# Differential cross-attention: scores of a whole unit in one group of four row groups, with projections, transposes and evacuations reordered

### What does this kernel compute?

```python
def _L1_xattn_ref(query, key, ...):        # query 16x64x256, key 16x256x256, H=16 heads of 16
    q1, q2 = split_heads(query @ q1_w.T), split_heads(query @ q2_w.T)
    k1, v1 = heads(key @ kv1_w.T)
    k2, _  = heads(key @ kv2_w.T)
    attn1 = softmax(einsum('bhqd,bhkd->bhqk', q1, k1) * SCALE)
    attn2 = softmax(einsum('bhqd,bhkd->bhqk', q2, k2) * SCALE)
    diff_attn = attn1 - (lambda_1 - lambda_2 + 0.1) * attn2
    x = einsum('bhqk,bhkd->bhqd', diff_attn, v1)
    ...
```

### Which lines change?

TensorE makes the scores of a whole unit (four row groups, both maps) in one group into banks 0 to 3, once in two half-steps, after that half-step's projection and transposes and not ahead of them. It waits until the exponentials of the whole unit before are done. VectorE's maxima of both halves wait for that one group. ScalarE evacuates the transposed halves two at a time at even half-steps, ahead of the exponentials, and drains that half-step's projection there too; at odd half-steps the drain stays between the two pairs of exponentials. VectorE's and GpSimd's lists keep their order.

```diff
-            sp.wait_ge(st["l1x"]["s_done"], 2 * UNITS)
+            sp.wait_ge(st["l1x"]["s_done"], UNITS)
...
-                def scores(j):
-
-                    u, hp = divmod(j, 2)
+                def scores(u):
+
                     b, g = divmod(u, C)
-                    wge(pe, s["exp_done"], j - 1)
+                    wge(pe, s["exp_done"], 2 * u)
                     for mp in range(2):
                         pe.wait_ge(s["kv_drained"], order[b, mp] + 1)
-                        for r in (2 * hp, 2 * hp + 1):
+                        for r in range(4):
                             m = score(r, mp, r, mp, g, b)
                     m.then_inc(s["s_done"], 1)
...
                 for j in range(2 * UNITS + 4):
-                    if j < 2 * UNITS:
-                        scores(j)
                     for b, item in kv_half(j):
                         project_kv(b, item)
                     if 0 <= j - 2 < 2 * UNITS:
                         transposes(j - 2)
+                    if j % 2 == 0 and j < 2 * UNITS:
+                        scores(j // 2)
                     if j % 2 == 0 and j >= 4:
                         values(j // 2 - 2)
...
                 for j in range(2 * UNITS + 3):
-                    if j >= 3:
-                        evac(j - 3)
+                    if j % 2 == 0:
+                        for done in (j - 3, j - 2):
+                            if 0 <= done < 2 * UNITS:
+                                evac(done)
+                        for b, item in kv_half(j):
+                            drain_kv(b, item)
                     if j < 2 * UNITS:
                         exps(j, 0)
-                    for b, item in kv_half(j):
-                        drain_kv(b, item)
+                    if j % 2:
+                        for b, item in kv_half(j):
+                            drain_kv(b, item)
                     if j < 2 * UNITS:
                         exps(j, 1)
...
                 def maxes(j):
                     u, hp = divmod(j, 2)
-                    dve.wait_ge(s["s_done"], j + 1)
+                    dve.wait_ge(s["s_done"], j // 2 + 1)
```

### What does the profiler show before the change?

The page is one execution under the profiler, slowest core; times in us unless marked ns, Lnnn a source line. Parts: engine busy times, 40 slices in busy tenths (PEclk is TensorE's granted clock), DMA queues, the critical chain, the costliest instruction groups (busy, mean ns, idle before and its releaser), DMA issues.

```text
span 1057.9 us, 20230 instructions
## 1 busy us (share of the span) xinstructions
PE 844.0 (80%) x7352; PEld 693.8 (66%) x7352; DVE 788.6 (75%) x1774; ACT 577.1 (55%) x1451; POOL 189.8 (18%) x234
## 2 busy tenths in 40 slices
PE   2799998967886359999995379999999724588896
PEld 2488886555564249999994137777777611477775
DVE  5278887697594638888884766888888589599995
ACT  1588884554543137677752247888888500224423
POOL 6000001031040510000035001111111191024324
PEclk9899999979987569999999578999999956689999
DMA  9122320211300146656634000111110500000001
GB/s 368 55 91 92 114 79 1 81 41 63 158 2 11 55 149 239 235 208 211 252 110 122 13 1 1 41 41 41 42 42 21 199 0 0 0 1 0 0 0 41
DMA packets 33073, 85.19 MB, mean 81 GB/s; under 512 B 5720, under 2 KB 15456, under 8 KB 28256
## 3 DMA queue, kind: packets, MB, share of 16 engines
q1 hardware_dynamic: 27376, 75.99, 19.9%
q0 software_dynamic: 1536, 4.20, 1.2%
q10 hardware_dynamic: 4080, 3.93, 1.1%
HBM read 62.61 MB, written 19.40 MB: 78 GB/s over the span
## 4 chain that ended last, share of the span: by engine, by line
PE 58%; DVE 23%; ACT 8%; issue 5%; POOL 3%; DMA 2%; SPq 0%; DVEq 0%; ACTq 0%; POOLq 0%
PE ps L582 22%; PE ps L907 8%; PE ps L614 7%; PE ps L620 4%; PE ps L561 4%; ACT e L1166 3%; PE ps L628 3%; DVE XN L1403 2%; DVE mx L1527 2%; PE ps L571 2%; POOL moe_in L1984 2%; PE ps L760 1%; ACT kts L1105 1%; PE ps L546 1%; DVE big_b L1924 1%
## 5 line engine op out<-in xcount | busy, mean ns | idle before, releaser
L1166 ACT ACTIVATE e<-ps,mx 128x256 f32<-128x256 f32 x256 | 119.0, 476 | 38.8 <-DVE mx L1527 38.6
L614 PE MATMUL ps<-kts,QM 32*128 32x256 f32 x768 | 94.5, 417 | 10.8 <-ACT e L1166 4.5
L1527 DVE TENSOR_REDUCE mx<-ps 128x4 f32<-128x1024 f32 x64 | 78.3, 1224 | 28.8 <-PE ps L614 28.0
L614 PEld LDWEIGHTS ps<-kts,QM 32*128 32x128 f32 x768 | 57.3, 192 | 31.7 <-issue 18.0
L582 PE MATMUL ps<-ctx_hi,kv_hi 128*128 128x256 f32 x192 | 60.9, 317 | 20.8 <-POOL ctx_lo L1950 17.4
L1789 DVE TENSOR_TENSOR w_lo<-big_a,w_hi 128x1024 fp32r<-128x1024 f32 x60 | 73.0, 1223 | 3.8 <-ACT w_hi L1276 3.7
L1276 ACT ACTIVATE w_hi<-big_a 128x1024 fp32r<-128x1024 f32 x60 | 63.2, 1060 | 16.3 <-PE ps L907 16.0
L582 PE MATMUL ps<-xb_hi,w_hi 128*128 128x256 f32 x240 | 69.0, 288 | 3.0 <-DVE xb_lo L1772 1.6
L1307 ACT ACTIVATE gact<-ps,bb1s 128x256 f32<-128x256 f32 x120 | 50.5, 472 | 38.4 <-PE ps L582 21.7
L2024 POOL TENSOR_TENSOR mt_lo<-mt,mt_hi 128x512 fp32r<-128x512 f32 x32 | 44.5, 1422 | 132.4 <-ACT mt L1371 132.4
L582 PE MATMUL ps<-xb_lo,w_hi 128*128 128x256 f32 x240 | 67.6, 281 | 0.0
(11 more groups left out here) (237 smaller groups left out, 2643.9 us busy)
## 6 DMA issues: line engine op xcount, KB each, us to landing
big_a<-in_we SPq DMA_DIRECT2D x30, 1024.0 KB, 6.6
ctxs<-in_ctxT SPq DMA_DIRECT2D x16, 256.0 KB, 2.9
ctx_parts<-ctx_hi SPq DMA_DIRECT2D x16, 256.0 KB, 2.0
ctx_parts<-ctx_lo SPq DMA_DIRECT2D x16, 256.0 KB, 2.7
ctx_hi<-ctx_parts SPq DMA_DIRECT2D x16, 256.0 KB, 2.7
ctx_lo<-ctx_parts SPq DMA_DIRECT2D x16, 256.0 KB, 3.3
moe_in<-big_b SPq DMA_DIRECT2D x1, 3840.0 KB, 18.1
xs<-moe_in SPq DMA_DIRECT2D x15, 256.0 KB, 5.2
```

The costliest lines, as they stand in the source:

```text
L614: return pe.matmul(ps[:, bank, half * SK:(half + 1) * SK], QM[32 * r:32 * r + 32, mp, g, b * 2 * S:(b + 1) * 2 * S], kts[32 * r:32 * r + 3 ...
L1166: i = act.activation((e1, e2)[mp][:, u % 4, r * SK:(r + 1) * SK], ps[:, r, mp * SK:(mp + 1) * SK], ACT.Exp, bias=mx[:, u % 4, n:n + 1], ac ...
L1527: dve.tensor_reduce(mx[:, u % 4, 4 * hp:4 * hp + 4], ps[:, 2 * hp:2 * hp + 2, :].rearrange("p r (m n) -> p (r m) n", m=2), X_AXIS, ALU.max ...
```

### How long did it take before?

| what | value |
|---|---|
| time, median of 3 | 1062.09 us (1058.33 to 1063.11) |
| profiled execution, its span | 1059.75 us, 1057.9 us |
| busy in the span: PE, DVE, ACT, POOL | 844.0, 788.6, 577.1, 189.8 us |
| stage touched | about 637 to 832 us of the span |
| 700 to 720 us: PE, DVE, ACT, POOL busy | 19.33, 16.74, 16.71, 2.39 us |
| 700 to 720 us: granted clock of PE | 1.00 |
| 640 to 820 us: score matmuls (line 614) | 440 records, mean 400 ns; 16 to a unit |
| 640 to 820 us: PE busy in each 20 us | 18.65 to 19.66 us |

### What was predicted before the run?

PE bounds the old kernel at 6.55 us a unit; the change makes a three-engine ring the bound, units of 7.43 and 8.65 us, mean 8.0, adding 47 us over 32 units: 1108 us, range 1086 to 1132.

### Faster or slower?

The kernel now needs 5.6% more time.

The changed kernel took 1119.37 us, median of 4 runs (1113.35 to 1121.88), against 1060.21 us for the kernel before in the same comparison: ratio 1.0557, 95% interval 1.0527 to 1.0587, slower by 59 us.

A forecast was written before the change was run, and what follows sets the result against it.

The forecast's parts named there:

- TensorE's saving: One score group a unit instead of two saves about 1.1 us of PE a unit, 35 us over 32 units, if PE stays the bound.
- The main cause: All four score banks refilled at once, so a unit's scores wait for the previous unit's last exponential: 7.43 us a unit.
- VectorE's place in the ring: VectorE's list keeps the previous half's inverse and combination between the two halves' maxima: 2.57 us from first to second.
- the ring: Chain over three engines: 2.57 us between maxima, 1.25 to exponentials, 2.42 for those, 1.19 to next maxima; 7.43 us a unit.
- The projection ahead of the scores: Every second unit, projection waits for the mid-exponential drain, then transposes and scores: 4.8 us for 3.6 us, about 8.65 us a unit.
- The evacuations: Moved ahead of the exponentials, they fit in ScalarE's wait for scores and maxima and cost nothing.
- The clock: With PE about two thirds busy, a lower granted clock would lengthen the sum; placed in the range's upper part, no size.
- The way to the other side: Maxima and exponentials of both halves overlap across units, PE stays the bound, 35 us return: 1030 us; faster by over 0.5%, 0.07.
- the forecast sum: Mean unit of 8.0 us, 1.5 us over 6.55 us; 32 units give 47 us of loss.

### Why was the prediction right, and where it was thin?

**TensorE's saving.** It was forecast that sixteen score records over four row groups would cost no more than eight over two (1.15 against 1.13 us), which frees about 35 us of TensorE. That held where the clock was full: 1.15 us in the changed kernel too. With the groups that ran slow, the score matmuls were busy 25.3 us less (69.2 us for 94.5 us), and TensorE's whole busy time did not fall (845.2 us for 844.0 us). The saving brought nothing, because TensorE had stopped being the bound: it was busy 15.80 us from 700 to 720 us, where it had been 19.33 us, and the rest was idle time. Over the stage it was busy for about three quarters (182.12 us of the 240 us from 640 to 880 us); the forecast was two thirds. The Trainium skill, in TensorEngine Tiling (Array Packing), section Gotcha 1: PSUM Pressure, says that row tiling raises the pressure on PSUM, since different row tiles write to different banks. It is so in this kernel: row group r writes to bank r, four row groups take all four score banks at once, and none is left to fill while another is read. The trace shows what that costs here: the maxima waited 89.3 us for scores, 28.8 us before.

**The main cause, forecast and shown.** All four score banks are refilled at once, so the scores of a unit wait for the last exponential of the unit before. That wait closes a ring, a chain in which each step waits for the one before and the first for the last: maxima of the first half, maxima of the second, exponentials, scores. The forecast was 7.43 us for it against the 6.55 us that a unit took before. With that wait alone put into the old kernel (one number in a semaphore wait, scores still in groups of eight, all orders as before) the kernel took 1152.15 us against 1061.38 us. With the grouping and its wait alone, and all orders as before, it took 1101.61 us against 1058.44 us, 43 of the 59 us. In the changed kernel the unit without a projection ahead of its scores took 7.41 us where the scores ran at full clock (maxima at 686.40 and 693.81 us).

**VectorE's place in the ring.** It was forecast that 2.57 us pass between the two maxima because the previous half's inverse and combination stand between them. The changed kernel shows 2.48 us, and with the two maxima put side by side it took 1106.75 us and not 1119.37 us, 11 to 13 us less.

**The projection ahead of the scores.** Every second unit was forecast at 8.65 us: TensorE waits for the drain in the middle of the exponentials, then projects, transposes, and only then makes scores. The trace has 8.62 us for it. With that projection put behind the scores the unit took 7.66 us at full clock, and the kernel 1109.47 us, 8 to 10 us less. The forecast counted such a unit in all sixteen batches; the trace shows TensorE waiting for that drain in fourteen.

**The evacuations.** They were forecast to cost nothing ahead of the exponentials. The trace bears it out in two units in a row: the first exponential starts 1.26 and 1.25 us after its maxima start (703.69 after 702.43, 712.05 after 710.80), so ScalarE was waiting for the maxima and not the other way round. No run put back the evacuations alone. But at full clock a batch, which is two units, one with the projection and one without, took 7.66 + 7.42 = 15.08 us with the evacuations moved and the projection behind the scores, and 7.42 + 7.75 = 15.17 us with all orders as before: no cost of the move shows.

**The clock, the term left out of the sum.** A lower granted clock was named as a risk and given no size; it is where the 1119 us measured part from the 1108 us forecast. In the changed kernel TensorE stood idle for 2.15 us ahead of four transposes at 707.86 us; they took 0.79 us for 0.66 us, and the scores behind them 2.09 us for 1.15 us. The granted clock was 1.00 (2.4 GHz) from 707 to 708 us and 0.50 (1.2 GHz) from 709 to 711 us, and the unit took 8.37 us for 7.41 us. Of the 29 groups of scores from 640 to 880 us, 13 took 1.51 us or more. The gap alone does not decide it: of fourteen gaps of 2.14 to 2.40 us ahead of those transposes in the same stretch, three had scores of 1.15 to 1.19 us behind them.

With four matmuls whose result nothing reads filling that idle time the clock was 1.00 in every 20 us from 660 to 860 us, a batch took 16.06 us where 7.43 + 8.65 = 16.08 us had been forecast, and the kernel took 1106.96 us, 48.5 us over the kernel before in that comparison; the forecast sum was 47 us. So the clock was worth 11 to 12 us (59.2 - 48.5 us by the losses over the kernel before, 12.4 us by the plain times), and the sum without it was right to 2 us. The Trainium skill, in TensorE: Matmul & The Clock Gate, section What's actually happening, describes a gate with two states, 2.4 GHz when the array has been busy and 1.2 GHz when it has been idle. The trace agrees on the two levels (1.00 and 0.50), and on idleness in eleven of the fourteen gaps.

**The way to the other side.** The rival was that TensorE stays the bound and its saving comes back in full, 1030 us. It would have needed maxima and exponentials of neighbouring units to overlap; the kernel took 1119.37 us, and the maxima waited 89.3 us in all for their scores, where it had been 28.8 us.

The parts at their sizes: the ring 2 x 7.43 us for two units, less the 13.1 us of a batch before, 1.76 us a batch, 28 us for sixteen; the projection 1.2 us in each of fourteen batches, 17 us; the clock 11 to 12 us. Their sum, 56 to 57 us, is an estimate and close to the 59 us measured.

### What carries over to other kernels?

Before merging two half-sized steps into one cheaper step, look at what lets the halves overlap: here two banks were filled while two were read, and the merged step needs all four, so it saved 1.1 us of TensorE a unit at full clock and made a ring of 7.4 to 8.6 us out of a unit of 6.55 us. Add up the ring, in the order of each engine's own list, before counting the saving. And price TensorE's new idle time not only as idle: work on the chain behind a new gap may run at the lower clock, as it did here behind eleven of fourteen gaps of about 2 us, at 11 to 12 us of 59.

### What did the runs show of the hardware?

- Sixteen float32 score records of 32 rows by 256 columns over four row groups took 1.15 us, and eight over two row groups 1.13 us, both at granted clock 1.00. At granted clock 0.50 the same sixteen took 2.09 us.
- More work on TensorE made the changed kernel faster: with four extra float32 matmuls (eight records, 1.89 us) at each odd half-step, 1106.96 us for 1119.37 us.
- A busy share alone doesn't tell the clock. With only the wait put into the old kernel TensorE shows 17.53 us busy of 20 at clock 0.76, more than the 15.80 us of the changed kernel at 0.91: a slow matmul is counted as busy for all its longer time.
- The same gap of 2.15 us ahead of the same transposes had scores of 1.15 us behind it at 692.60 us and of 2.09 us at 708.64 us.
